# Attention with both heads' scores behind each other in shared banks, and values' norm and output product in small parts

### What is the reference?

```python
q = einsum('bchw,oc->bohw', x, Wq).reshape(b * h, d, H, W)      # 8 heads of 32 channels; k and v likewise
q, k = sigmoid(q), sigmoid(k)
v = v / maximum(norm(v, axis=1, keepdims=True), 1e-12)
Ik, Ikv = integral(k), integral(einsum('bfhw,bghw->bfghw', k, v))
for w in (1, 2, 4):                                              # windows of 28, 14 and 7 pixels
    wk, wkv = box(Ik, H // w), box(Ikv, H // w)
    attn = einsum('bdhw,bdfhw->bfhw', q, wkv)
    norm = einsum('bdhw,bdhw->bhw', q, wk)
    outs.append(attn / (norm + 1e-6))
y = x + einsum('bchw,oc->bohw', concatenate(outs), Wout) + bout  # x here is the layer's input; q, k, v are of its group norm
```

### What does the change do?

The two heads' score rows of a unit are put behind each other and cut together into chunks, so that a chunk can hold the end of one head and the beginning of the other: 136 chunks an image for 176. The output product is cut in 8 quarters of image and channel half instead of 4 halves. The values' norm is done by block of key pixels (square, sum) and by head (product). The places of the other products move, and the loops over images on all engines but for the prologue become straight code.

```diff
-        def at_slot(w, u):
-            return (0, width(0, u), 2 * HALF)[w]
+        def at_slot(w, u, e=0):
+            both = width(0, u) + width(1, u)
+            return (e * both, e * both + width(0, u), 4 * HALF + e * tall2 * S)[w]
...
-        in_unit = [pieces((width(0, u) + width(1, u)) // S) for u in range(NU)]
+        in_unit = [pieces(2 * (width(0, u) + width(1, u)) // S) for u in range(NU)]
...
-        Y_AT = [17, 19, 21, 23]
-        QK_AT = list(range(36, 44))
-        V_AT = list(range(44, 44 + NB))
+        Y_AT = list(range(15, 23))
+        QK_AT = list(range(32, 40))
+        V_AT = list(range(40, 40 + NB))
...
-        OUT0_AT, OUT1_AT = 35, 8
+        OUT0_AT, OUT1_AT = 35, 7
...
-        RES_AT, XN_AT, VN_AT, V3_AT = 28, 34, 51, 3
+        RES_AT, XN_AT, VN_AT, V3_AT = 26, 30, V_AT[-1] + 3, 3
...
-            def lengths(b):
-                dve.wait_ge(k.s_vf, since(NB * (b + 1)))
-                for a, z, t in sq:
-                    dve.tensor_tensor(t[:, 0:(z - a) * C], flat[:, a * C:z * C], flat[:, a * C:z * C],
-                                      ALU.mult).then_inc(k.s_sq, 1)
-                for i, (a, z, t) in enumerate(sq):
-                    dve.wait_ge(k.s_sq, since(2 * b + i + 1))
-                    dve.tensor_reduce(norm[:, 0, a * HEADS:z * HEADS], ...)
+            def squares(b, t):
+                dve.wait_ge(k.s_vf, since(NB * b + t + 1))
+                dve.tensor_tensor(sq[:, t % 4], vf[:, t, :], vf[:, t, :], ALU.mult).then_inc(k.s_sq, 1)
+            def length(b, t):
+                dve.wait_ge(k.s_sq, since(NB * b + t + 1))
+                dve.tensor_reduce(norm[:, 0, t * HEADS:(t + 1) * HEADS], ...)
...
-                dve.tensor_tensor(by_head, by_head, norm[:, 1, :].unsqueeze(2)
-                                  .broadcast_to([BP, NB * HEADS, HD]), ALU.mult).then_inc(k.s_vn, 1)
+            def v_norm(b, p):
+                dve.wait_ge(k.s_rn, since(2 * b + 2))
+                for e in range(2 * p, 2 * p + 2):
+                    one = norm[:, 1, :].rearrange("p (t h) -> p t h", h=HEADS)[:, :, e:e + 1]
+                    at = vf[:, :, e * HD:(e + 1) * HD]
+                    dve.tensor_tensor(at, at, one.broadcast_to([BP, NB, HD]), ALU.mult).then_inc(k.s_vn, 1)
...
-                    if u == VN_AT:
-                        lengths(b + 1)
+                    if u - 1 in V_AT:
+                        squares(b + 1, V_AT.index(u - 1))
+                    if u - 2 in V_AT:
+                        length(b + 1, V_AT.index(u - 2))
                     if u == VN_AT + 1:
-                        norm_v(b + 1)
-                    if u - VN_AT - 2 in range(PAIRS - 1):
-                        v_low(b + 1, u - VN_AT - 2)
+                        one_over_length(b + 1)
+                    if u - VN_AT - 2 in range(PAIRS):
+                        v_norm(b + 1, u - VN_AT - 2)
+                    if u - VN_AT - 4 in range(PAIRS - 1):
+                        v_low(b + 1, u - VN_AT - 4)
...
-            with dve.Fori(1, B - 1) as b:
+            for b in range(1, B - 1):
                 image(b, False, False)
...
             def y_product(b, j, bank):
-                mt, h = divmod(j, 2)
+                mt, c = divmod(j, 4)
                 pe.wait_ge(k.s_otlo, since(KT * (b + 1)))
                 for kt in range(KT):
-                    mm = three_passes(pe, ring[:, bank, 0:HALF], ...
+                    mm = three_passes(pe, ring[:, bank, 0:QUARTER], ...
```

More of the change, by code:

```diff
@@ L1525, in stage_attention @@
         NORMS = NW * PIX
+        tall2 = sum(window_reach(S // WINDOWS[MASKED])) + RB
         units = [(p, h, t) for p in range(PAIRS) for h in range(2)
@@ L1550, in pieces, with chunk_at @@
             return list(zip(cuts, cuts[1:]))
-        in_unit = [pieces((width(0, u) + width(1, u)) // S) for u in range(NU)]
-        first_chunk = [2 * sum(map(len, in_unit[:u])) for u in range(NU + 1)]
+        in_unit = [pieces(2 * (width(0, u) + width(1, u)) // S) for u in range(NU)]
+        first_chunk = [sum(map(len, in_unit[:u])) for u in range(NU + 1)]
         def chunks(u):
             return in_unit[u]
-        def chunk_at(u, e=0, i=0):
-            return first_chunk[u] + (e and e * len(in_unit[u])) + i
+        def chunk_at(u, i=0):
+            return first_chunk[u] + i
         NCH = chunk_at(NU)
-        Y_AT = [17, 19, 21, 23]
-        QK_AT = list(range(36, 44))
-        V_AT = list(range(44, 44 + NB))
+        Y_AT = list(range(15, 23))
+        QK_AT = list(range(32, 40))
+        V_AT = list(range(40, 40 + NB))
         others = sorted(Y_AT + QK_AT + V_AT)
-        NQK, NY, PLACES = len(QK_AT), len(Y_AT), NCH + len(others)
-        assert PLACES % RING == 0
+        NQK, NY, USED = len(QK_AT), len(Y_AT), NCH + len(others)
+        PLACES = -(-USED // RING) * RING
+        QUARTER = PIX // 4
         def place(n):
@@ L1639, in stage_attention @@
         low2 = window_reach(S // WINDOWS[MASKED])[1]
-        tall2 = sum(window_reach(S // WINDOWS[MASKED])) + RB
-        sm = sb("sm", [BP, SLOTS, 2, 2, 2 * HALF + tall2 * S], F16)
+        sm = sb("sm", [BP, SLOTS, 2, 2 * (2 * HALF + tall2 * S)], F16)
         mask = sb("mask", [BP, tall2 * S], F16)
@@ L1648, in stage_attention @@
         ot = sb("ot", [128, KT, 2, PIX], F16)
-        sq = [(a, min(a + 4, NB), t[0:BP].rearrange("p k q -> p (k q)")) for a, t in ((0, xn), (4, qf))]
+        sq = xn[0:BP].rearrange("p k q -> p (k q)")[:, 0:4 * C].rearrange("p (s c) -> p s c", c=C)
         w32 = ot[:].rearrange("p k a q -> p (k a q)").bitcast(F32)
@@ L1764, in _ @@
             image(0, True, False)
-            with sp.Fori(1, B - 1) as b:
+            for b in range(1, B - 1):
                 image(b, False, False)
@@ L1781, in _, with smallest @@
             pool.wait_ge(k.s_const, since(80))
-            def smallest(b, u, e):
+            def smallest(b, u):
                 p, h, t = units[u]
@@ L1789, in smallest @@
                 lo, _ = rows(MASKED, h, t)
-                of = at_slot(1, u) + (lo - rows(1, h, t)[0]) * S
-                at, into = (lo - (RB * t - low2)) * S, at_slot(MASKED, u)
-                pool.wait_ge(k.s_lo, since(NCH * b + chunk_at(u, e + 1)))
+                at = (lo - (RB * t - low2)) * S
                 if not zero(b) or u >= SLOTS:
                     pool.wait_ge(k.s_av2, since(freed(b, MASKED, u)))
-                pool.tensor_tensor(sm[:, u % SLOTS, e, :, into:into + m], sm[:, u % SLOTS, e, :, of:of + m],
-                                   mask[:, at:at + m].unsqueeze(1).broadcast_to([BP, 2, m]), ALU.mult
-                                   ).then_inc(k.s_smp, 1)
+                for e in range(2):
+                    of, into = at_slot(1, u, e) + (lo - rows(1, h, t)[0]) * S, at_slot(MASKED, u, e)
+                    whole = [i for i, (_, z) in enumerate(chunks(u)) if z >= of + m]
+                    pool.wait_ge(k.s_lo, since(NCH * b + chunk_at(u, whole[0] + 1)))
+                    pool.tensor_tensor(sm[:, u % SLOTS, :, into:into + m], sm[:, u % SLOTS, :, of:of + m],
+                                       mask[:, at:at + m].unsqueeze(1).broadcast_to([BP, 2, m]), ALU.mult
+                                       ).then_inc(k.s_smp, 1)
             def normalised(b, m, i):
@@ L1808, in image @@
                 for u in range(NU):
-                    for e in range(2):
-                        smallest(b, u, e)
+                    smallest(b, u)
                     if not first and 0 <= u - OUT1_AT < 2 * NW:
@@ L1816, in _ @@
             image(0, True)
-            with pool.Fori(1, B) as b:
+            for b in range(1, B):
                 image(b, False)
@@ L1871, in qk_low, with one_over_length @@
                                          ALU.mult, ALU.subtract).then_inc(k.s_qlo, 1)
-            flat = vf[:].rearrange("p t c -> p (t c)")
-            by_head = flat.rearrange("p (h d) -> p h d", d=HD)
-            def lengths(b):
-                dve.wait_ge(k.s_vf, since(NB * (b + 1)))
-                for a, z, t in sq:
-                    dve.tensor_tensor(t[:, 0:(z - a) * C], flat[:, a * C:z * C], flat[:, a * C:z * C],
-                                      ALU.mult).then_inc(k.s_sq, 1)
-                for i, (a, z, t) in enumerate(sq):
-                    dve.wait_ge(k.s_sq, since(2 * b + i + 1))
[L1884 to L1888, removed]
+            def squares(b, t):
[3 more added lines that the diff above has]
+                dve.wait_ge(k.s_sq, since(NB * b + t + 1))
+                dve.tensor_reduce(norm[:, 0, t * HEADS:(t + 1) * HEADS],
+                                  sq[:, t % 4].rearrange("p (h d) -> p h d", d=HD), AX.X, ALU.add
+                                  ).then_inc(k.s_n2, 1)
+            def one_over_length(b):
                 dve.wait_ge(k.s_n1, since(b + 1))
@@ L1902, in v_low, with low @@
                                              v[:, :, e, 0, 0:HD], ALU.mult, ALU.subtract).then_inc(k.s_vlo, 1)
```

(121 more changed lines are left out.)

### What did one profiled run look like?

One profiled execution on the slowest core, in us unless ns is written; L12 is line 12 of the kernel. 1 busy time (PEld: TensorE's weight loads), 2 busy tenths in 40 slices (PEclk: granted clock), 3 DMA queues, 4 the chain that ended last, 5 costly groups with the idle time before them and its releaser, 6 DMA issues. The chain is left out here.

```text
span 5010.9 us, 105867 instructions
## 1 busy us (share of the span) xinstructions
PE 4530.9 (90%) x42616; PEld 3382.1 (67%) x42616; DVE 2637.4 (53%) x4107; ACT 2249.6 (45%) x4153; POOL 642.7 (13%) x756
## 2 busy tenths in 40 slices
PE   4499999999999767899999999999969988899887
PEld 2298898998998734566666666666746555555554
DVE  5644444444444267444444444344437767776674
ACT  4534334334334167333333333333327656666564
POOL 0000000000000000000000000000005445454454
PEclk9799999999999988899999999999979988998898
DMA  4322312312312152412212213122122232322331
GB/s 166 90 57 74 90 56 74 91 55 74 91 55 74 40 181 94 106 55 64 86 59 82 65 54 95 50 86 62 55 68 80 75 91 80 95 74 67 93 83 49
DMA packets 166275, 392.98 MB, mean 78 GB/s; under 512 B 39334, under 2 KB 108438, under 8 KB 161612
## 3 DMA queue, kind: packets, MB, share of 16 engines
q1 hardware_dynamic: 165804, 386.44, 25.8%
HBM read 300.32 MB, written 66.18 MB: 73 GB/s over the span
## 5 line engine op out<-in xcount | busy, mean ns | idle before, releaser
L140 PE MATMUL m_ps_y<-weights,m_hh 128*112 128x512 f16 (+1 forms) x6720 | 1356.3, 358 | 21.3 <-DVE m_hh L1404 21.3
L140 PE MATMUL l_ps_h<-l_xo,weights 128*128 128x224 f16 (+1 forms) x13824 | 1196.5, 246 | 0.6 <-ACT l_h L964 0.6
L140 PEld LDWEIGHTS l_ps_h<-l_xo,weights 128*128 128x128 f16 x13824 | 1162.9, 96 | 34.5 <-issue 0.9
L140 PEld LDWEIGHTS m_ps_y<-weights,m_hh 128*112 128x112 f16 x6720 | 838.9, 130 | 454.2 <-DVE m_hh L1404 24.4
L1908 DVE SCALAR_TENSOR_TENSOR a_sm<-a_ring,a_sm 112x392 f16<-112x392 f32 (+9 forms) x1408 | 626.8, 492 | 253.3 <-ACT a_sm L2052 250.6
L2052 ACT ACTIVATE a_sm<-a_ring 112x392 f16<-112x392 f32 (+9 forms) x1408 | 558.2, 451 | 320.7 <-PE a_ring L2168 211.2
L1795 POOL TENSOR_TENSOR a_sm<-a_sm,a_mask 112x392 f16<-112x392 f16 (+4 forms) x640 | 524.2, 831 | 630.7 <-DVE a_sm L1908 573.3
L2189 PE MATMUL a_acc<-a_sm,a_v 112*64 112x392 f16 (+7 forms) x6720 | 540.6, 293 | 33.8 <-ACT a_raw L2035 23.0
L1427 DVE TENSOR_TENSOR m_y<-m_ps_y,m_y 112x512 f16<-112x512 f32 x280 | 177.7, 637 | 714.1 <-ACT m_y L1381 714.1
L1381 ACT ACTIVATE m_y<-m_ps_y 112x512 f16<-112x512 f32 x280 | 154.3, 551 | 826.5 <-PE m_ps_y L140 826.5
L2156 PE MATMUL a_ring<-a_stacks 128*112 128x336 f16 (+11 forms) x1984 | 430.1, 303 | 80.5 <-DVE a_sm L1908 53.9
(11 more groups left out here) (177 smaller groups left out, 4017.6 us busy)
## 6 DMA issues: line engine op xcount, KB each, us to landing
l_cm<-pos_d SPq DMA_DIRECT2D x56, 882.0 KB, 6.5
m_cm<-pos_d SPq DMA_DIRECT2D x56, 882.0 KB, 5.8
a_stacks<-q_d SPq DMA_DIRECT2D x288, 98.0 KB, 2.2
h_d<-l_h SPq DMA_DIRECT2D x56, 448.0 KB, 3.2
o_h<-h_d SPq DMA_DIRECT2D x56, 448.0 KB, 3.3
m_h<-h_d SPq DMA_DIRECT2D x56, 448.0 KB, 4.0
l_row<-pos_d SPq DMA_DIRECT2D x56, 441.0 KB, 8.2
m_row<-pos_d SPq DMA_DIRECT2D x56, 441.0 KB, 6.7
```

The lines of the kernel that those rows point to most:

```text
L140: mm = pe.matmul(out, lhs(a), rhs(b), start=start and i == 0, stop=stop and i == 2, skip_group_check=True)
```

### How long did it take before?

| what | us |
|---|---|
| median of 3 runs | 5011.43 |
| the profiled execution's own time | 5012.68 |
| its span in the profile | 5010.9 |
| TensorE busy in the span | 4530.9 (90%) |
| VectorE, ScalarE, GpSimd busy | 2637.4, 2249.6, 642.7 |
| attention: from one image's square of the values to the next one's (4032.8 to 4189.5) | 156.7 |

### What was expected?

The prediction took TensorE to set the pace in the attention stage. Its terms, 84 + 17 + 24 - 16, summed to 109 us won, giving 4902 us, range 4825 to 4970.

### What happened to the run time?

New time over old: 1.0027, so close to no change.

The changed kernel takes 5021.26 us (median of 11 runs) where the kernel before, on the same chip, takes 5008.74: the ratio is 1.0027, with a 95% interval from 1.0018 to 1.0036. It became slower by a quarter of a per cent.

A forecast was written before the change was run, and what follows sets the result against it.

The forecast's parts named there:

- TensorE sets the pace, VectorE's work as such is off the path: Attention stage, 156.7 us an image: TensorE busy about nine tenths, VectorE about seven; VectorE's saved work mostly off the path.
- The norm in small parts: Values' norm as short pieces between units: three quarters of 15.5 us won, 12 us in each of seven images, 84 us.
- Straight code: Loop over images unrolled: TensorE's idle time for issue goes, 2.8 us a turn, 17 us won for six turns.
- the first term: Values' norm in short pieces: three quarters of the 15.5 us of idle time and lower clock won, 84 us.
- Shared banks: Forty chunks fewer an image: of TensorE's 40.6 us bank waits in 900 us, 3 us an image credited, 24 us.
- Quarters of the output product: Output product: its 72 matmuls an image double, each with a 100 ns weight load, partly hidden; 2 us an image, 16 us lost.

### Why was the prediction wrong?

The prediction was 109 us faster; the kernel became 12 us slower. What turned a gain into a loss is a term that the sum did not have: two products that TensorE can only do when VectorE has prepared their input now wait for it. TensorE waits 24.9 us for the input of the output product and 29.2 us for that of the q product in 900 us, where the kernel before waited 0 and 9.8 us. With the output product one unit later and the input's norm, which prepares the q product, one unit earlier, and nothing else changed, the kernel took 4983.4 us, 38 us less than the changed kernel and 0.5% less than the kernel before. The largest error of size is the term for the values' norm, 84 us in the sum and 26 us measured.

The two waits have two causes, and the prediction counted neither. The first is the new places: the output product comes in the unit (a pair of heads, a half of the output, a block of keys) directly behind VectorE's last instruction for it, where a unit lay between before; the input's norm kept one unit between itself and the q product, but moved from a unit without GpSimd's masks to one with them, and became 1.1 us longer. The second is the shared banks: with fewer and larger chunks of scores, TensorE had 0.2 us of work left in front of the q product when the norm began, for 2.2 us before. With each head's own chunks put back alone it had 2.0 us again, and the two waits fell to 14.4 and 17.2 us, with the places as they are. So of the 19.4 us more that TensorE waits for the q product's input about 12 belong to the shared banks and 7 to the new place. The 38 us are what more lead gave back, not what the moves took away: one unit earlier leaves the norm two units ahead of the q product, more than it ever had.

Point by point:

- **TensorE sets the pace, VectorE's work as such is off the path: right where it was tried.** With the 64 products of the norm left out, 37.7 us of VectorE's time, the kernel took 5021.5 us for 5021.3.
- **The norm in small parts, counted as 84 us: the mechanism was right, the size was not.** With the norm on all values at once put back alone, the kernel took 5048.2 us: the parts win 26 us, 3.7 us an image for the 12 counted (in a kernel that has the two waits; without them it was not tried). Of the 8.1 us idle that the prediction read in the norm's stretch, 2.7 us were TensorE's idle time for issue, the turn of the loop; and with the norm in parts the stretch still has 2.8 us idle and a clock of 0.70 in its first 10 us. The clock's loss was counted as if this hole alone caused it.
- **Straight code, counted as 17 us: for the most part counted twice.** The wait for issue did go (14.1 us in 900 before, 1.2 us after, with the gathers). But it lay inside the stretch of whose idle time the first term had already taken three quarters. No run measured the straight code alone.
- **Shared banks, credited with 24 us: wrong in sign in this kernel.** The wait for a bank fell from 40.6 to 6.6 us, and the wait of the gathers (scores times values) for the same low parts went from none to 29.7 us, their wait for the copy of the accumulators from 17.4 to 25.0. Gathers stand a fixed number of places, not of microseconds or rows, behind their unit, and the places have become fewer: that explains the shift by argument. With each head's own chunks put back alone, the kernel took 5010.8 us, 11 us less. The 40 instructions fewer an image are real (ScalarE is busy 27 us less), but nothing waited for them.
- **Quarters of the output product, counted as 16 us lost: not measured by a run.** In the trace 18 matmuls of 392 columns take 3.0 us and 18 of 196 columns 1.6 us at full clock, so about 1 us an image; but the first 18 of an image, behind the wait, take 3.1 us. In all, TensorE's busy time for the product rose from 103.3 to 118.9 us, 15.6 us, near the forecast.

Together, from 5009: 26 us won by the norm's parts, 38 us given back by more lead, 11 us lost by the shared banks make 5032. The 38 and the 11 overlap, since the shared banks are part of the two waits (54.1 us in 900 together, 31.6 with each head's own chunks), so this sum is no decomposition; the 11 us to the measured 5021 are that overlap, the straight code, the quarters, the rest of the moves and the ways in which all these act on each other, and stay unseparated. The last are not small: the two moves gave 7 and 20 us alone and 38 together. With the wait for the output product gone, TensorE's gathers waited longer (29.7 to 40.7 us in 900) while ScalarE, which copies their scores, waited longer for GpSimd (40.5 to 48.6 us); that the one causes the other is read from the timeline and was not tried by a run. Why the second move adds more when the first is made was not followed further; the mean granted clock was 0.91 in the changed kernel and with the output product's move alone, 0.93 with the input's norm's, 0.94 with both.

### What carries over to other kernels?

Where one engine sets the pace and the others feed it in a fixed order, a change of places is a change of its own, and so is a change of the size of the pieces. For every product, set the work that the pacing engine still has in front of it, when its input is begun, against the time that the input takes, before and after. Counting units alone would have shown the lost lead of the output product here, and not that of the q product, whose distance in units stayed the same. Idle time read from a stretch should be split by what ended it before it is credited to a cause, and each microsecond credited once. When a wait for a buffer goes away, look which wait for the same data stands behind it.

### What did the runs show of the hardware?

A VectorE copy of 4 elements took 0.69 us and a float32 tensor_scalar of 784 elements 1.35 us, where they took 0.16 and 0.68 us in the kernel before, when they began while GpSimd was masking: the copy began 0.36 us into the first of two masks of 1.0 us and ended as that mask did. The products of the values' norm, with two inputs in SBUF, were long beside masks too: one of 112 x 224 took from 0.37 to 1.33 us, 0.63 in the mean, and the eight together 4.7 us an image, where one product on all values took 2.0. The Trainium skill, "SBUF — State Buffer", section "Who interferes with whom", says that VectorE in a two-port mode and GpSimd hold a shared port pair for a whole instruction, and the other blocks fully, and that a VectorE instruction with two SBUF inputs contends with a GpSimd instruction that reads SBUF; the copy's end agrees, and which mode an instruction ran in the trace does not show. In the changed kernel this made the input's norm 1.1 us longer, of 4.8 us that TensorE waited for it. With the norm one unit earlier its tensor_scalars were as long (median 1.37 us), and TensorE no longer waited for them.
